# Four-layer graph network on one core: ScalarE scales all four own rows in the second attention layer, moved rows are shifted a tick later, two key banks

**Profiler page.** How to read it: one execution, slowest core, us unless ns; L and a number is a source line. 1 busy time by engine, 2 the same in 40 slices (tenths; PEclk the granted TensorE clock), 3 DMA queues, 4 the chain that set the end, 5 groups by cost and what they waited for, 6 DMA issues and landing times. The chain is left out here.

```text
span 6397.3 us, 74087 instructions
## 1 busy us (share of the span) xinstructions
PE 4260.0 (67%) x18797; PEld 3091.6 (48%) x18797; DVE 4604.8 (72%) x15011; ACT 3125.1 (49%) x6788; POOL 3809.3 (60%) x3139
## 2 busy tenths in 40 slices
PE   2488882058885988588866678997898477880000
PEld 1177772047774877477512224556777355560000
DVE  5645554644444876699599996968887899957776
ACT  0033331023332665588555556766776377772333
POOL 5767775767774777565255525721111688747776
PEclk9599996579997999799877778998999688895555
DMA  8944446954443997899698888989997678756665
GB/s 315 371 78 79 79 74 193 378 159 80 80 80 78 321 311 280 270 316 316 213 305 295 304 266 327 399 306 324 341 347 287 225 278 292 274 199 233 237 239 196
DMA packets 616389, 1558.26 MB, mean 244 GB/s; under 512 B 126988, under 2 KB 283090, under 8 KB 599038
## 3 DMA queue, kind: packets, MB, share of 16 engines
q1 hardware_dynamic: 430270, 1159.75, 51.8%
q0 software_dynamic: 185696, 393.77, 22.3%
HBM read 794.19 MB, written 811.66 MB: 251 GB/s over the span
## 5 line engine op out<-in xcount | busy, mean ns | idle before, releaser
L864 POOL DMA_INDIRECT NS<-e_tot,e_idx x392 | 633.5, 1616 | 241.5 <-ACT e_tot L1118 92.5
L1802 POOL DMA_INDIRECT l_eg<-HBT,k_nsrc x392 | 481.4, 1228 | 351.9 <-POOLq L161 120.6
L989 DVE TENSOR_SCALAR e_eq<-e_pk,z_skey 128x128 f32<-128x128 f32 x588 | 186.9, 345 | 627.6 <-DMA NS<-e_tot,e_idx 598.1
L2408 PE MATMUL l_pm<-k_w_L3b,l_zt 128*128 128x258 f32 x1568 | 414.2, 424 | 118.5 <-ACT l_o L2467 117.8
L1255 POOL DMA_INDIRECT XH<-n_o,z_home x392 | 384.2, 980 | 165.6 <-issue 113.1
L2382 PE MATMUL l_ps<-l_a,k_ident 128*128 128x512 f32 x392 | 309.0, 881 | 222.9 <-DVE l_a L2660 211.6
L2546 ACT ACTIVATE l_a<-l_a,l_eshare 128x64 f32<-128x64 f32 (+1 forms) x980 | 280.5, 373 | 308.8 <-DVE l_eshare L2064 308.8
L2408 PE MATMUL l_pm<-k_w_L1b,l_zt 128*128 128x264 f32 x1568 | 384.0, 400 | 51.1 <-ACT l_o L2467 50.8
L2022 DVE SCALAR_TENSOR_TENSOR l_erun<-l_erun,k_same,l_eg 128x260 f32<-128x260 f32 (+2 forms) x880 | 414.9, 471 | 3.3 <-issue 0.2
L2408 PEld LDWEIGHTS l_pm<-k_w_L3b,l_zt 128*128 128x128 f32 x1568 | 328.5, 215 | 180.6 <-issue 126.9
L2737 DVE BATCH_NORM_STATS2 l_bs<-l_a 128x6 f32<-128x256 f32 x1016 | 402.1, 413 | 1.3
(11 more groups left out here) (442 smaller groups left out, 13304.1 us busy)
## 6 DMA issues: line engine op xcount, KB each, us to landing
HBT<-l_o SPq DMA_DIRECT2D x196, 528.0 KB, 4.3
l_a<-HBT SPq DMA_DIRECT2D x156, 528.0 KB, 6.0
GSUMS<-l_erun SPq DMA_DIRECT2D x72, 1056.0 KB, 5.9
NS<-z_zero SPq DMA_DIRECT2D x100, 520.0 KB, 9.1
l_a<-XH SPq DMA_DIRECT2D x98, 528.0 KB, 6.0
HA<-n_o SPq DMA_DIRECT2D x98, 528.0 KB, 4.6
l_a<-HA SPq DMA_DIRECT2D x98, 528.0 KB, 6.8
X<-l_z SPq DMA_DIRECT2D x98, 520.0 KB, 7.7
```

What stands on the lines that cost most here:

```text
L864: pool.indirect_dma_start(out=nodes, out_offset=bass.IndirectOffsetOnAxis(ap=idx[q % DEEP][:, k:k + 1], axis=0), in_=tot[q % 2][:, k, :], ...
L1802: pool.indirect_dma_start(out=self.g[b % self.ng][:, k, :], out_offset=None, in_=self.table, in_offset=bass.IndirectOffsetOnAxis(ap=self.i ...
L2408: last = pe.matmul(self.pm[h][:, i, 0:self.wc], zt[:, k, h * (J // 2) + i, :], self.weight[:, k, 0:self.wc], start=k == 0, stop=k == KC - 1)
```

**Starting point.**

| what | value |
|---|---|
| time, median of 3 runs | 6393.06 us (6388.5 to 6402.69) |
| the profiled execution's own time | 6399.0 us |
| its span | 6397.3 us |
| busy over the span | PE 67%, DVE (VectorE) 72%, ACT (ScalarE) 49%, POOL (GpSimd) 60% |
| phase `l2` | about 3170 to 3840 us of the span |
| phase `l5` | about 4960 to 5740 us of the span |
| busy in 1600 to 1760 us (phase `e1`) | DVE 73.25, ACT 62.59, POOL 126.98 of 160 us |
| POOL between its instructions in 1440 to 1920 us, waiting for nothing shown ("issue") | 43.9 and 43.2 us of 480 |
| POOL waiting for DMA or ACT in 1440 to 1920 us | 11.1 and 0.6 us of 480 |
| one small DVE step of the variance (L2750, L2756) | 156 and 153 ns, 127 of each |

**Reference program.**

```python
# hypergraph layer, twice: rows are summed into hyperedges, and these into nodes
h  = x @ W_n2e;  e = relu(segment_sum(norm_n2e[:, None] * h[node_idx], edge_idx))
h2 = e @ W_e2n;  n = segment_sum(norm_e2n[:, None] * h2[edge_idx], node_idx)

# attention layer (4 heads of 64), run twice in the second layer, each time with an elu behind it
h = (x @ W).reshape(n, 4, 64)
alpha = softmax over the edges into each dst, the node's own edge included
out = segment_sum(h[src] * alpha[:, :, None], dst) + b

# wrapping of every layer
def _layernorm(x, axis=-1, eps=1e-05):
    m = mean(x); v = var(x)
    return (x - m) / sqrt(v + eps)
```

**Change tried.** In kind `l1b` ScalarE scales all four own rows of a region 0 tile (`self_act` 4 instead of 2), so that VectorE's multiply for the other two falls away (`sa < J` in `weigh`). The copy of the ids moves from VectorE to ScalarE, with a semaphore that SyncE waits on before it reloads the buffer. The variance takes one wide add in place of two and folds the next add; the addition of epsilon moves to GpSimd in `l1b` only. In `l3a`, `vshift`, `vnorm0`, `vnorm1` and `vout1` come one tick later. The hypergraph phase `e1` gets a second `pk` bank.

```diff
-        pk = s.ps("pk", [P, 2, P * 2])
+        pk = [s.ps(f"pk{b}", [P, 2, P * 2]) for b in range(1 if listing else 2)]
+        KD = len(pk)
...
-                        if q > 1:
-                            pe.wait_ge(s_eq, q - 1)
+                        if q > KD:
+                            pe.wait_ge(s_eq, q - KD)
...
             for k, name in enumerate(("vvar", "vroot", "vshift", "vnorm0", "vnorm1", "vout1")):
-                L[name] = L["vbody"] + 1 + k
+                L[name] = L["vbody"] + 1 + k + (k > 1)
...
                 sp.wait_ge(self.s_u, u - self.rr + 1)
+                if self.kind == "l1b":
+                    sp.wait_ge(self.s_id, u - self.rr + 1)
...
+                if self.kind == "l1b":
+                    pool.tensor_scalar(self.ve[b][:], self.ve[b][:], EPS, None, ALU.add).then_inc(self.s_eps, 1)
+                    pool.wait_ge(self.s_eps, q + 1)
                 pool.tensor_tensor(self.rs[b][:], self.ve[b][:], S["minus_half"][:, 0:2 * J], ALU.pow).then_inc(self.s_rs, 1)
...
+        now = self.tile(tick, "body") if kind == "l1b" else None
+        if now:
+            u, region, t = now
+            col = region * C + J * t
+            act.wait_ge(self.s_rin[u % self.rr], 16 * (u // self.rr + 1))
+            act.activation(S["ids"][:, col:col + J], self.r[u % self.rr][:, :, D], ACT.Copy).then_inc(self.s_id, 1)
...
-            dve.tensor_copy(S["ids"][:, col:col + J], r[:, :, D])
             dve.tensor_tensor(a[:, :, 0:D], a[:, :, 0:D], r[:, :, 0:D], ALU.add).then_inc(self.s_u, 1)
...
-        lk.link(dve.tensor_tensor(mv[:, :, 0], bs[:, :, 1], bs[:, :, 4], ALU.add))
-        yield
-        lk.link(dve.tensor_tensor(mv[:, :, 1], bs[:, :, 2], bs[:, :, 5], ALU.add))
-        yield
-        lk.settle(dve)
-        lk.link(dve.scalar_tensor_tensor(gap[:], gap[:], float(D // 4), gap[:], ALU.mult, ALU.mult))
-        yield
-        lk.settle(dve)
-        lk.link(dve.tensor_tensor(mv[:, :, 1], mv[:, :, 1], gap[:], ALU.add))
+        lk.link(dve.tensor_tensor(mv[:], bs[:, :, 1:3], bs[:, :, 4:6], ALU.add))
+        yield
+        lk.settle(dve)
+        lk.link(dve.scalar_tensor_tensor(gap[:], gap[:], 0.25, gap[:], ALU.mult, ALU.mult))
...
-        dve.tensor_scalar(ve[:], mv[:, :, 1], 1.0 / D, EPS, ALU.mult, ALU.add).then_inc(self.s_var, 1)
+        if self.kind == "l1b":
+            dve.scalar_tensor_tensor(ve[:], mv[:, :, 1], 1.0 / D, gap[:], ALU.mult, ALU.add).then_inc(self.s_var, 1)
+            return
+        lk.link(dve.scalar_tensor_tensor(ve[:], mv[:, :, 1], 1.0 / D, gap[:], ALU.mult, ALU.add))
+        yield
+        lk.settle(dve)
+        dve.tensor_scalar(ve[:], ve[:], EPS, None, ALU.add).then_inc(self.s_var, 1)
...
-        layer_phase(nc, S, "l2", dict(kind="l1b", rows=T["HBT"], rw=RW, resid=x1, out=T["X2"], self_act=2, slots=FIRST),
+        layer_phase(nc, S, "l2", dict(kind="l1b", rows=T["HBT"], rw=RW, resid=x1, out=T["X2"], self_act=4, slots=FIRST),
```

More of the change, by code:

```diff
@@ L988, in targets @@
                     for k, (spread_tile, own) in enumerate(((0, 0), (1, 1), (0, 1))):
-                        ins = dve.tensor_scalar(eq[d][:, k, :], pk[:, spread_tile, 0:P], mine[:, own:own + 1], None, ALU.is_equal)
+                        ins = dve.tensor_scalar(eq[d][:, k, :], pk[q % KD][:, spread_tile, 0:P], mine[:, own:own + 1], None, ALU.is_equal)
                         if k == 2:
@@ L1094, in _ @@
                     if q:
-                        if q > 1:
-                            pe.wait_ge(s_eq, q - 1)
+                        if q > KD:
+                            pe.wait_ge(s_eq, q - KD)
                         for k in range(2):
                             key = S["skey"][:, column(q) + k:column(q) + k + 1].to_broadcast([P, P])
-                            mm = pe.transpose(pk[:, k, 0:P], key, S["ident"][:])
+                            mm = pe.transpose(pk[q % KD][:, k, 0:P], key, S["ident"][:])
                         mm.then_inc(s_pk, 1)
@@ L2190, in __init__ @@
             self.s_ee = s.sem("elu_exp_ready")
+            self.s_id = s.sem("node_ids_kept")
         self.z = None
@@ L2224, in __init__ @@
             self.s_var = s.sem("variance_ready")
+            self.s_eps = s.sem("variance_guarded")
             self.s_rs = s.sem("rstd_ready")
```

**Forecast.** VectorE was taken to bound l2, and GpSimd to be nearly full in l5 and to fill e1. Gains of 42 us in l2, 12 in l5 and 3 from variance in l5 and l6 sum to 57 off 6393: 6336 us, range 6300 to 6378.

**Effect.** Faster: a run takes 0.52% less time than it did.

The kernel after the change took 6359.53 us (median of 4 runs, 6355.89 to 6365.66) beside 6391.22 us of the kernel before in the same measurement: a ratio of 0.9948, 95% interval 0.9931 to 0.9965, or 31.7 us less (22 to 44). Measured a second time (6 runs, beside 17 of the kernel before) it took 6371.59 us and the ratio was 0.9957 (0.9942 to 0.9972), 21.7 us less by the medians. The forecast was 57 us less.

What follows compares the result with a forecast made beforehand.

Steps and rivals of the forecast that it cites:

- The term for that phase: l2, the second attention layer: of about 50 us taken off VectorE, 42 us counted as gain.
- about 50 us were to leave VectorE: l2: multiply 30 us, idle time before it perhaps a few, id copies 8 us, variance steps 8 to 12 us.
- the idle time in front of the multiply: l2: VectorE's idle time there, 14 us in 39 tiles, may give a few us more.
- a tick more takes that away: l5: a later tick removes VectorE's wait for the moved rows' root, 36.9 us of 480; phase gives back 12 us.
- GpSimd's fullness: l5: GpSimd about 96% full, so the phase gives back 12 us instead of the 50 that VectorE waits.
- 1 to 2 were to be gained: l6, the last phase: one variance step less in l5 and l6 gives 3 us together.
- the second bank gave nothing: e1: GpSimd's chain of scatters fills the time, so the second bank gives nothing.
- The strongest rival: l2: ScalarE's added work comes between exp and VectorE's elu, kernel at 6460 us; slower by over 0.2%: chance 0.05.
- the 118 us of the sum: l2: ScalarE gains 49 times 2.0 us and 98 small copies, some 118 us, rising from 60% to about 80% busy.

**Why the prediction was right in direction and too large in size.**

**The main cause.** The kernel is faster because the second attention layer's phase, where VectorE is the bound (681 of 730 us busy), lost the multiply of two of its four own rows. With the own rows shared as before and all else changed, the kernel took 6393.08 us, ratio 0.9992 (0.998 to 1.0004); that phase took 722.8 us, and 703.6 us with all rows on ScalarE. In the same measurement the whole change took 6371.59 us, 21.5 us less. With the changes in that phase alone the kernel took 6370.68 us, ratio 0.9959 (0.9943 to 0.9975), about what the full change gives (0.9948 and 0.9957 in two measurements).

**The term for that phase was mis-sized: 42 us forecast, 26.5 us measured.** The work itself was read well: about 50 us were to leave VectorE, 43.0 us did. The forecast gave 8 of the 50 us back as waits, because exp, norm and own rows follow in order on ScalarE; VectorE's idle time grew by 16.5 us, twice that, and hardly any of it was for ScalarE (waits of 1.8 and 0.8 us). 6.5 us of it are the wait in front of the head products, where VectorE needs TensorE's sum of two tiles ago, and TensorE needs VectorE's elu before it. The forecast had read the idle time in front of the multiply, 15.6 us, as something that might fall with the multiply; it belongs to that wait, and grew to 22.1 us. Most of the rest stands in the phase's last 110 us, where VectorE's idle time grew from 26.2 to 35.8 us, and to 34.8 us with the multiply back in place; why is open. The removed work came back at two rates: 19.2 us of 28.2 for the multiply, 7.3 us of 14.8 for the small copies and steps.

**The step that failed for the moved rows: "a tick more takes that away", worth 12 us; it was worth nothing.** VectorE's 43.9 us wait for the moved rows' root did fall, by 35.5 us. But the scatter that frees the moved rows' buffer also came a tick later, and the load of five tiles on waits for it: the load queue's wait for the scatters rose from 28.8 to 270.9 us, and VectorE's wait for that load from 5.8 to 21.5 us. The wait for the masked root, which GpSimd takes, rose from 6.5 to 20.8 us, that for ScalarE's output by about 5.6 us; together 35.6 us. With the moved rows back on their old tick and all else changed the phase took 784.5 us, with the later tick 785.2 to 787.2 us. The forecast had put the wait at about 50 us in the phase, where the trace has 43.9, and let GpSimd's fullness cap the gain (about 96% by its sum, 97% by its rows). That GpSimd is what caps it is not shown: only the 14.3 us wait for it directly. That the buffer is held a tick longer could be read from the code: five buffers and a load two ticks ahead of use.

**What was not foreseen: the last phase lost 14.2 us where 1 to 2 were to be gained.** With one step less in the variance there, GpSimd's indirect DMAs start earlier inside VectorE's large two-input steps or just ahead of them, and take longer; GpSimd is the pace of that phase. With the old variance put back in that phase alone it took 641.0 us and GpSimd was busy 475.75 us, against 652.0 to 653.6 us and 488.3 to 490.4 us with the new one. The link from the steps to the long DMAs is read from the timelines of eight traces, 17 to 22 of 429 DMAs over 1.4 us with the old variance and 43 to 46 with the new; no run moved the large steps by themselves.

The Trainium skill, in "SBUF — State Buffer", section "SBUF: two separate sides", says that VectorE and GpSimd share a pair of ports as an exclusive lock, that a VectorE operation with two SBUF inputs takes it against a GpSimd operation that reads SBUF, and that the one that starts first holds it for its whole instruction. The traces agree for an indirect DMA, which reads its row numbers from SBUF, that starts later than 0.02 us into such a step: all 581 in the last phases of the eight traces ended 0.84 to 0.96 us after the step. By their recorded starts they do not agree on who waits: 30 DMAs that started up to 0.04 us ahead of a step took 2.09 to 2.18 us (others as close took 1.0 us), while none of the large steps took more than 1.26 us.

**What held.** In the second hypergraph layer the second bank gave nothing: alone it took 6399.0 us, ratio 1.0007 (0.9993 to 1.0022), with TensorE's 77 us of waiting gone and GpSimd as full as before. The strongest rival, ScalarE as the new bound of the attention phase, did not come about: it is busy 73% there and was forecast at about 80%; it gained 99 us, not the 118 us of the sum.

**The sum.** By the phases of the traces the change is worth 26.5 us in the attention phase, 3.3 us in the one with the moved rows, about 3 us of small differences between them, less 14.2 us in the last: 18.7 us. The 31.7 us of the first measurement hold about 13 us that no phase shows which the change touches with effect; the stretch ahead of the first node phase lasts 2057.0 to 2072.2 us from one execution to the next, with one bank or two. The second measurement, 21.7 us less, is nearer to the sum. Which of the two is the better value stays open. Both times lie in the forecast range, but the 57 us of the forecast are 1.8 and 2.6 times the two measured gains, and the range held although it had no term for the loss of the last phase.

**What to carry to other kernels.**

Work taken from a full engine comes back in part only: look at the wait that stands behind the removed instruction, and ask whether the engine merely reaches it sooner. Where GpSimd issues the indirect DMAs and sets the pace, look at what VectorE runs when they start, before shortening VectorE's list there; here 4.3 us less on VectorE cost 14.6 us on GpSimd. A stage moved a tick later holds its buffer a tick longer: count the buffers against the ticks before counting the wait that it removes.

**What the runs showed of the hardware.**

An indirect DMA on GpSimd that starts inside a VectorE multiply or add of two 128x1024 float32 operands in SBUF (1.20 to 1.26 us long) ends 0.84 to 0.96 us after that step, whenever it started in it; alone it takes about 1.0 us. One that starts at the step's beginning, within 0.01 us, takes 1.01 us; of those that start about 0.03 us ahead of it 30 took 2.09 to 2.18 us and a few 1.0 us. So what a meeting costs depends on where the DMA starts: in a phase of 429 of them, 94 starts inside such steps left GpSimd 473.6 us busy, and 70 that came earlier in the step, with 7 in place of 1 just ahead of one, 488.3 us.

A GpSimd step on 128x8 elements for the epsilon took 241 ns in the median in the attention phase, but 746 ns on average in its middle and 3.0 us at most. VectorE waited for the root behind it only once, at the end of the phase, 3.9 us where it had been 1.7 us.
